# First chunk of a bilinear recommender: the sixth block of embeddings gathered by GpSimd instead of picked by TensorE

**Trace summary.** The page is one execution under the profiler, slowest core; times in us unless marked ns, Lnnn a source line. Parts: engine busy times, 40 slices in busy tenths (PEclk is TensorE's granted clock), DMA queues, the critical chain, the costliest instruction groups (busy, mean ns, idle before and its releaser), DMA issues.

```text
span 568.6 us, 6900 instructions
## 1 busy us (share of the span) xinstructions
PE 505.9 (89%) x2482; PEld 213.7 (38%) x2482; DVE 449.6 (79%) x418; ACT 74.1 (13%) x83; POOL 288.1 (51%) x296
## 2 busy tenths in 40 slices
PE   3838953999999999999999799999997999999973
PEld 1313321444444434444444344444443344444420
DVE  4748954787997988879979797878796888899852
ACT  3133230101002002010012012010110100000014
POOL 5777774477777777777777777773000000000000
PEclk9878875999999999999999999999999899999996
DMA  6454999536555586365557564564573662556800
GB/s 148 143 140 84 218 330 228 140 63 159 125 139 122 138 193 160 89 152 121 138 123 188 121 165 115 125 142 111 121 176 71 151 149 64 137 115 157 187 17 1
DMA packets 49295, 77.70 MB, mean 137 GB/s; under 512 B 14514, under 2 KB 22122, under 8 KB 48110
## 3 DMA queue, kind: packets, MB, share of 16 engines
q1 hardware_dynamic: 40046, 72.53, 52.1%
q0 software_dynamic: 9216, 4.74, 4.8%
HBM read 14.30 MB, written 0.01 MB: 25 GB/s over the span
## 4 chain that ended last, share of the span: by engine, by line
PE 75%; DVE 4%; DMA 2%; issue 2%; SPq 1%; ACT 1%; DVEq 0%
PE sums L534 42%; PE Y L520 28%; DVE Q L828 2%; PE sums L498 2%; PE Y L489 2%; DMA EV<-EV 1%; SPq L405 1%; PE Y L507 1%; PE Y L625 1%; DVE HL L809 1%; DMA stack<-HL 0%; PE Y L628 0%; ACT HL L742 0%; DVE a_stack L797 0%; DVE EV L803 0%
## 5 line engine op out<-in xcount | busy, mean ns | idle before, releaser
L828 DVE SCALAR_TENSOR_TENSOR Q<-Y,pair_bias,EV 128x1024 f32<-128x1024 f32 x264 | 324.5, 1278 | 68.0 <-PE Y L520 39.5
L476 POOL DMA_INDIRECT nat<-in_emb,xs x288 | 286.6, 995 | 98.9 <-issue 87.2
L534 PE MATMUL sums<-Q,mlpW 128*64 128x512 f32 x1104 | 260.3, 604 | 0.0
L520 PE MATMUL Y<-stack,pairW 128*128 128x512 f32 x624 | 177.4, 419 | 19.9 <-issue 10.9
L520 PEld LDWEIGHTS Y<-stack,pairW 128*128 128x128 f32 x624 | 109.7, 191 | 119.1 <-issue 79.2
L534 PEld LDWEIGHTS sums<-Q,mlpW 128*64 128x64 f32 x1104 | 70.8, 137 | 140.3 <-issue 127.9
L688 ACT CAST HL<-EV 128x1024 fp32r<-128x1024 f32 x24 | 25.0, 1048 | 183.2 <-DMA stack<-HL 149.9
L588 PE MATMUL Y<-HL,mlpW 125*32 125x512 bf16 x480 | 37.8, 446 | 4.7 <-DVE HL L779 4.7
L779 DVE TENSOR_SCALAR HL<-Q,H 125x2048 bf16<-125x2048 f16 x48 | 33.7, 758 | 9.7 <-PE Y L588 9.7
L809 DVE TENSOR_TENSOR HL<-EV,HL 128x1024 fp32r<-128x1024 f32 x24 | 29.2, 1215 | 1.1 <-ACT HL L688 1.1
L661 ACT COPY EV<-Y 128x1024 f32<-128x1024 f32 x12 | 12.2, 1015 | 134.2 <-PE Y L489 119.9
(11 more groups left out here) (54 smaller groups left out, 90.7 us busy)
## 6 DMA issues: line engine op xcount, KB each, us to landing
stack<-HL SPq DMA_DIRECT2D x368, 128.0 KB
mix<-EV SPq DMA_DIRECT2D x24, 256.0 KB, 3.8
nat<-in_emb,xs POOLq DMA_INDIRECT x288
mlpW<-in_mlp_weights SPq DMA_DIRECT2D x3, 1088.0 KB, 11.7
EV<-EV SPq DMA_DIRECT2D x24, 128.0 KB, 2.5
mlpW<-in_emb SPq DMA_DIRECT2D x6, 500.0 KB
pairW<-Q SPq DMA_DIRECT2D x8, 320.0 KB, 6.7
pairW<-EV SPq DMA_DIRECT2D x8, 320.0 KB, 5.4
```

The costliest lines, as they stand in the source:

```text
L476: nc.gpsimd.indirect_dma_start(nat[:, nat_slot(J, n), t, r * E:(r + 1) * E], None, emb, bass.IndirectOffsetOnAxis(ap=xs[:, n * TB + t, f:f ...
L520: mm = nc.tensor.matmul(Y[slot][:, s, :], pairW[:, tile * PARTS:(tile + 1) * PARTS], stack[:, field_at(i, n)[1], s, :], start=(k == 0), st ...
L534: mm = nc.tensor.matmul(acc(n)[s * M1:(s + 1) * M1, :], mlpW[:, g, s, :], Q[:, where, s, :], start=(g == 0), stop=(g == NG - 1))
L828: nc.vector.scalar_tensor_tensor(out=Q[:, at % Q_SLOTS, :, :], in0=Y[slot][:], scalar=pair_bias[:, g:g + 1], in1=second, op0=ALU.add, op1= ...
```

**Starting point.**

| | before |
|---|---|
| median of 3 runs | 568.91 us (568.27 to 569.59) |
| the profiled execution: its time, its span | 570.39 us, 568.6 us |
| TensorE busy (matmul) | 505.9 us, 89% |
| VectorE (DVE) busy | 449.6 us, 79% |
| GpSimd (POOL) busy | 288.1 us, 51% |
| ScalarE (ACT) busy | 74.1 us, 13% |
| first pair product starts | 94.50 us |
| TensorE busy from 110 to 545 us | 424.75 us of 435 |

**Computes.**

```python
B, F, E, VOCAB = (2048, 24, 32, 1000)          # samples, fields, width, rows per field
...
e = emb[x + OFFSETS]                            # B x 24 x 32, rows of a table of 24,001 x 32
z = e.mean(axis=2)
a = relu(z @ se_w1.T)
A = relu(a @ se_w2.T)
v = e * A[:, :, None]
# 276 pairs (i, j), for e and for v: (t_i @ bl_W[p] + bl_b[p]) * t_j
concat_p = concatenate([_bilinear(e, bl_W, bl_b), _bilinear(v, bl_W, bl_b)], axis=1)
h = _bn_relu(concat_p @ w1 + b1, g1, be1)       # 64 wide, statistics over the batch
h = _bn_relu(h @ w2 + b2, g2, be2)              # 32 wide
return sigmoid((h @ w3 + b3).squeeze(1))
```

**Patch.** Only five blocks of the first chunk are picked; their tables, matrices of ones and zeros, and spread indices are made as before. For the sixth block GpSimd computes the row numbers of the first chunk's last four fields (`first_names`) and issues 16 indirect gathers in front of those of chunk 1. TensorE transposes the gathered rows into the same buffer in which the sixth block was picked. The numbering of the `nat` buffers and of the waits on them moves by one block, and the loads of `mlpW` wait for five blocks at most.

```diff
--- before.py
+++ after.py
@@ -28,6 +28,7 @@
 
 
 PICK = 8
+PICKED = 5
 PART_SLOTS = 2
 HOT_SLOTS = 4
 SPREAD_SLOTS = 2
@@ -243,6 +244,7 @@
 
         xs = sb("xs", [PARTS, B // PARTS, F], I32)
         field_base = sb("field_base", [PARTS, F], I32)
+        first_names = sb("first_names", [PARTS, TB, FIELDS_PER_BLOCK], I32)
         row_numbers = sb("row_numbers", [PARTS, PICK], I32)
         stats1 = sb("stats1", [PARTS, 4 * 6])
         stats2 = sb("stats2", [2 * M2, NCH * 6])
@@ -262,9 +264,9 @@
         spare_ev = EV[:, 6:9, :, :].rearrange("p j s b -> p (j s b)")[0:VP, WP:]
         spare_hl = HL[:].rearrange("p j s k b -> p (j s k b)")
         spare_q = Q[:].rearrange("p k s b -> p (k s b)")[0:VP, WP:]
-        tables = [spare_mlp[:, k * TABLE:(k + 1) * TABLE] for k in range(NB)]
-        rests = [spare_mlp[:, (NB + k) * TABLE:(NB + k + 1) * TABLE] for k in range(PART_SLOTS)]
-        lows_at = (NB + PART_SLOTS) * TABLE
+        tables = [spare_mlp[:, k * TABLE:(k + 1) * TABLE] for k in range(PICKED)]
+        rests = [spare_mlp[:, (PICKED + k) * TABLE:(PICKED + k + 1) * TABLE] for k in range(PART_SLOTS)]
+        lows_at = (PICKED + PART_SLOTS) * TABLE
         lows = [spare_mlp[:, lows_at:lows_at + TABLE // 2].bitcast(BF16), spare_ev[:, 0:TABLE // 2].bitcast(BF16)]
         hots = [spare_hl[0:VP, k * HOT // 2:(k + 1) * HOT // 2].bitcast(BF16) for k in range(HOT_SLOTS)]
         spread_x = [spare_q[:, k * HOT // 2:(k + 1) * HOT // 2].bitcast(F16) for k in range(SPREAD_SLOTS)]
@@ -308,7 +310,7 @@
         x_in, base_done, idx_done = sem("x_in"), sem("base_done"), sem("idx_done")
         names_done, names_ready, x_floated, pick_ready = sem("names_done"), sem("names_ready"), sem("x_floated"), sem("pick_ready")
         x_rows_done, x_turned_ready = sem("x_rows_done"), sem("x_turned_ready")
-        table_in = [sem(f"table_in{J}") for J in range(NB)]
+        table_in = [sem(f"table_in{J}") for J in range(PICKED)]
         rest_done, parts_ready = sem("rest_done"), sem("parts_ready")
         spread_done, spread_ready = sem("spread_done"), sem("spread_ready")
         hot_ready, hot_used = sem("hot_ready"), sem("hot_used")
@@ -336,10 +338,10 @@
 
         def gathered_through(J, n):
 
-            return (((n - 1) * NB + J) // NAT_BLOCKS + 1) * GATHERS
+            return ((n * NB + J - PICKED) // NAT_BLOCKS + 1) * GATHERS
 
         def nat_slot(J, n):
-            return ((n - 1) * NB + J) % NAT_BLOCKS
+            return (n * NB + J - PICKED) % NAT_BLOCKS
 
         mlp_groups = [range(c * NG // MLP_PIECES, (c + 1) * NG // MLP_PIECES) for c in range(MLP_PIECES)]
         block = ctx.enter_context(nc.Block())
@@ -360,7 +362,7 @@
             load_table(1)
             sp.dma_start(w_low, pair_weights).then_inc(w_in, 16)
             sp.dma_start(up_raw, up).then_inc(up_in, 16)
-            for J in range(2, NB):
+            for J in range(2, PICKED):
                 load_table(J)
             sp.dma_start(gate_down[:].rearrange("p j r -> p (j r)"), down).then_inc(down_in, 16)
             sp.dma_start(pair_bias[:], biases).then_inc(bias_in, 16)
@@ -387,7 +389,7 @@
             for c in range(MLP_PIECES):
 
                 last = (mlp_groups[c].stop * 2 * M1 - 1) // TABLE
-                sp.wait_ge(hot_used, PICK * (last + 1 if last < NB else NB))
+                sp.wait_ge(hot_used, PICK * min(last + 1, PICKED))
                 load_mlp(c)
             sp.dma_start(vec1[:], vectors1).then_inc(vectors_in, 16)
             sp.dma_start(vec2[:], vectors2).then_inc(vectors_in, 16)
@@ -463,27 +465,33 @@
             later = xs[:, TB:, :]
             nc.gpsimd.tensor_tensor(later, later, field_base[:].unsqueeze(1).to_broadcast([PARTS, B // PARTS - TB, F]),
                                     ALU.add).then_inc(idx_done, 1)
-            pool.wait_ge(idx_done, 1)
-
-            for n in range(1, NCH):
-                for J in range(NB):
-                    m = (n - 1) * NB + J - NAT_BLOCKS
+            named = slice(PICKED * FIELDS_PER_BLOCK, F)
+            nc.gpsimd.tensor_tensor(first_names[:], xs[:, 0:TB, named],
+                                    field_base[:, named].unsqueeze(1).to_broadcast([PARTS, TB, FIELDS_PER_BLOCK]),
+                                    ALU.add).then_inc(idx_done, 1)
+            pool.wait_ge(idx_done, 2)
+
+            for n in range(NCH):
+                for J in range(0 if n else PICKED, NB):
+                    m = n * NB + J - PICKED - NAT_BLOCKS
                     if m >= 0:
-                        pool.wait_ge(t_done, m // 2 + 1)
+
+                        pool.wait_ge(t_done, 1 if m == 0 else (m - 1) // 2 + 2)
                     for t in range(TB):
                         for r in range(FIELDS_PER_BLOCK):
                             f = FIELDS_PER_BLOCK * J + r
                             nc.gpsimd.indirect_dma_start(
                                 nat[:, nat_slot(J, n), t, r * E:(r + 1) * E], None, emb,
-                                bass.IndirectOffsetOnAxis(ap=xs[:, n * TB + t, f:f + 1], axis=0)
+                                bass.IndirectOffsetOnAxis(ap=xs[:, n * TB + t, f:f + 1] if n else first_names[:, t, r:r + 1],
+                                                          axis=0)
                             ).then_inc(gathered[nat_slot(J, n)], 16)
 
 
         @block.tensor
         def _(pe):
-            def fill_rows(k, slot, n):
-
-                for J in (2 * k, 2 * k + 1):
+            def fill_rows(blocks, slot, n):
+
+                for J in blocks:
                     pe.wait_ge(gathered[nat_slot(J, n)], gathered_through(J, n))
                     for t in range(TB):
                         mm = nc.tensor.transpose(Y[slot][:, J % 2, t * PARTS:(t + 1) * PARTS],
@@ -540,7 +548,7 @@
                 if kind == "group":
                     fill_products(k, slot, n)
                 elif kind == "rows":
-                    fill_rows(k, slot, n + 1)
+                    fill_rows((2 * k, 2 * k + 1), slot, n + 1)
                 else:
                     fill_gates(k, slot, n + 1)
 
@@ -579,7 +587,7 @@
                     pe.wait_ge(en_ready, 1)
                 parts = (upper(tables[J]), upper(rests[J % PART_SLOTS]), lows[J % PART_SLOTS])
                 for k in range(PICK):
-                    if k % 4 == 0 and J + 1 < NB:
+                    if k % 4 == 0 and J + 1 < PICKED:
                         spread_rows(2 * (J + 1) + k // 4)
                     pe.wait_ge(hot_ready, J * PICK + k + 1)
                     for a, part in enumerate(parts):
@@ -596,7 +604,10 @@
             spread_rows(1)
             for k in range(NPAIR):
                 pick_rows(2 * k)
-                pick_rows(2 * k + 1)
+                if 2 * k + 1 < PICKED:
+                    pick_rows(2 * k + 1)
+                else:
+                    fill_rows((2 * k + 1,), 0, 0)
                 if k == 0:
                     pe.wait_ge(down_in, 16)
                 else:
@@ -643,9 +654,9 @@
 
             def take_rows(k, slot, n):
                 if n == 0:
-                    act.wait_ge(hot_used, 2 * PICK * (k + 1))
-                else:
-                    act.wait_ge(t_done, (n - 1) * NPAIR + k + 1)
+                    act.wait_ge(hot_used, PICK * min(2 * k + 2, PICKED))
+                if n or k == NPAIR - 1:
+                    act.wait_ge(t_done, (n - 1) * NPAIR + k + 2 if n else 1)
                 for J in (2 * k, 2 * k + 1):
                     if n == 1 and J < 4:
 
@@ -692,7 +703,7 @@
                 nc.scalar.activation(half_sums(n), acc(n)[M1:2 * M1, :], ACT.Identity, bias=vec1[M1:2 * M1, 0:1]
                                      ).then_inc(halves_moved, 1)
 
-            for J in range(NB):
+            for J in range(PICKED):
                 if J == 3:
                     act.wait_ge(w_in, 16)
                     nc.scalar.copy(w_high, w_low).then_inc(hi_w, 1)
@@ -702,8 +713,7 @@
                 take_spread(2 * J + 1)
                 if J == 3:
                     take_rows(0, 0, 0)
-                if J == 5:
-                    take_rows(1, 1, 0)
+            take_rows(1, 1, 0)
             take_rows(2, 0, 0)
             hidden(0)
             high(0, 0)
@@ -768,11 +778,11 @@
                 nc.vector.tensor_tensor(lows[J % PART_SLOTS], rest, upper(rest), ALU.subtract).then_inc(parts_ready, 1)
 
             cut_table(0)
-            for J in range(NB):
+            for J in range(PICKED):
                 dve.wait_ge(spread_ready, 2 * (J + 1))
                 for k in range(PICK):
                     at = J * PICK + k
-                    if k == 4 and J + 1 < NB:
+                    if k == 4 and J + 1 < PICKED:
                         cut_table(J + 1)
                     if at >= HOT_SLOTS:
                         dve.wait_ge(hot_used, at - HOT_SLOTS + 1)
```

**Forecast.** The prediction took the kernel to be bound by its transfers until the first product matmul, with gate_down queued behind the last table. Sum: 568.9 - 5.2 + 0.7 = 564.4 us, between 561.5 and 567.0.

**Outcome.** The kernel now needs 0.53% less time.

Over 20 runs each, the changed kernel took 567.93 us (563.75 to 570.47) and the kernel before 570.51 us (568.27 to 574.69): a ratio of 0.9947, 95% interval 0.9929 to 0.9966, or 3.0 us less (1.9 to 4.1). The three runs of before that were known beforehand are among its 20, and their median is 1.6 us lower. The medians of the 20 runs differ by 2.6 us.

The account below looks back on a forecast made before the run.

Parts of the forecast that it names:

- the queue holds the first stage: Until the first product matmul: transfers were said to bound the kernel; the sixth table's removal brings that matmul to about 89.5.
- the 5 us of picks: First stage, sixth block: picks of 5 us and the DVE work were said not to be what ends this stage.
- the wait for gate_down behind the last table: Before block 2's picks: matmul idle 9.57 us until 40.96; all up to the first product was said to hang on it.
- the gain at the front: From gate_down's wait to the first product: everything was to move 5.2 us earlier, the product from 94.50 to about 89.5.
- one table's share, 5.2 us: Transfer queue before gate_down: three tables and gate_down landed between 25.3 and 40.9, about 5.2 us each; one leaves.
- what reaches the end: First product to kernel end: of the 5.2 us gained, all but 0.7 us was to remain, giving 564.4 us.
- the slack of the gathers: Last transposes, moving from 407.7 to near 402.5: the 16 us of slack was to shrink to 2.
- took off 0.7 us: Last transposes: allowance of 0.7 us off the gain, as landing of the last gathered rows may eat the 2 us slack.
- near 400: GpSimd, issue of the last gather: 16 more gathers add 20.8 us, the 11.5 us wait vanishes, so issued near 400.
- GpSimd's wait of 11.5 us: GpSimd's gather chain: this wait should vanish; if it stayed, last gather near 411 and the time about 573 us.

**Why the prediction had the direction right and the size wrong.**

**The cause.** The kernel became 3.0 us faster (1.9 to 4.1) because the sixth table left the transfer queue ahead of gate_down, the 9 KB of gate weights for which TensorE waits before it picks block 2 (blocks count from 0). In the profiles the first pair product came 7.2 us earlier and the span was 4.2 us shorter. Part of the 7.2 us was lost because the 16 gathers that replaced the picks made GpSimd's chain of 304 gathers the one that TensorE's last transposes wait for: 16 gathers more on top cost 20.1 us in the profile, and leaving out the last 16 took the time from 0.9947 to 0.9896 of the kernel before.

**Right: the queue holds the first stage, the picks do not.** The prediction said that the 5 us of picks and VectorE's work of the sixth block are off the path, and that the wait for gate_down behind the last table is on it. With the sixth table still loaded, and the block still gathered, the ratio was 1.0008 (0.9981 to 1.0035): the gain was gone. With only gate_down moved ahead of the tables and all six blocks picked it was 0.9852 (0.9808 to 0.9896): the gain was larger.

**Too small, by up to 2 us: the gain at the front.** The prediction took one table's share, 5.2 us, and carried it through unchanged to the first product at 89.5 us. In the changed kernel's profile the wait itself ended 5.8 us earlier (40.96 to 35.14). The low half of the pair weights, with which the filling of `pairW` starts, moved by 7.1 us (47.92 to 40.78), and the first product by 7.2 us (94.50 to 87.28). The extra 1.3 us came in the picks between. TensorE's idle time ahead of them fell from 9.57 to 2.24 us, and the clock that it was granted was higher: the following windows of the kernels before and after (busy us by engine and instructions, PEclk, DMA share, GB/s) show it. Before:

```profile
41.00:47.00 6.00, 6.00 (x50) 1.94 (x50) 2.69 (x3) 1.01 (x1) 4.74 (x5) 0.50 0.18 34
```

After:

```profile
35.00:41.00 6.00, 5.86 (x60) 2.26 (x64) 5.32 (x7) 1.29 (x2) 4.76 (x5) 0.72 0.57 120
41.00:47.00 6.00, 5.65 (x98) 2.06 (x86) 6.00 (x6) 2.67 (x3) 5.11 (x3) 1.00 0.42 87
```

In the six microseconds after the wait TensorE had been granted the lower level, 1.2 GHz (0.50), throughout; now it had 0.72 of full speed and then the upper level, 2.4 GHz. This profile is the best of three with the same front: with 16 gathers more on top the first product came at 87.78, and without the last 16 at 89.36, only 5.1 us earlier than before, as forecast.

**Wrong: what reaches the end.** This is the step that failed. The prediction did see that the slack of the gathers would shrink to about 2 us, took off 0.7 us for them, and put at nothing whatever else happens between the first product and the end. In the profiles 3.0 of 7.2 us did not reach the end.

At the last transposes, 2.2 us were gone. The gathers ended where the prediction said (399.7 us against "near 400"); their rows arrived 2.6 us later, at 402.3. GpSimd's wait of 11.5 us for TensorE is gone from the trace, so nothing that it shows ties this time to the start of the products. In this execution the last transposes could not start more than 5.0 us earlier than before (407.7 to 402.7), whatever was won at the front. A margin of 2 us between two chains, neither known to a microsecond, is no margin.

The wait itself was only 1.4 us, because TensorE had lost time before it. Around 310 us it was 8.2 us ahead of the kernel before (317.78 to 309.59; 1.0 of it won near 200 us, where VectorE waited 1.1 us for a transfer in place of 2.1), at the transposes of the fifth block 6.6. Between them it waits 1.8 us for a stack and 1.3 us for VectorE, in both kernels nearly alike; but then it was granted the lower clock in the kernel after and not before. Timeline and window before:

```profile
317.78 2.79 PE L534 MATMUL sums<-Q,mlpW 128*64 128x512 f32 x12
322.29 1.16 PE L520 MATMUL Y<-stack,pairW 128*128 128x512 f32 x4 [1.72 <-DMA stack<-HL]
...
325.52 2.79 PE L534 MATMUL sums<-Q,mlpW 128*64 128x512 f32 x12
...
323.80:327.20 3.40, 2.35 (x10) 0.93 (x12) 3.40 (x4) 0.00 (x0) 2.74 (x3) 1.00 0.90 213
```

After:

```profile
309.59 2.80 PE L542 MATMUL sums<-Q,mlpW 128*64 128x512 f32 x12
314.21 1.17 PE L528 MATMUL Y<-stack,pairW 128*128 128x512 f32 x4 [1.82 <-DMA stack<-HL]
...
317.85 3.86 PE L542 MATMUL sums<-Q,mlpW 128*64 128x512 f32 x12
...
316.60:320.00 3.40, 3.30 (x8) 1.27 (x10) 2.45 (x4) 0.00 (x0) 2.49 (x4) 0.50 0.90 215
```

Two other runs lost time at the same place, without waiting for rows: without the last gathers, a lead of 6.1 us became 3.2 (granted clock 0.50 from 317.8 to 324.6), and with gate_down moved forward 9.2 became 6.2 (0.51 from 314.9 to 321.8). In the changed kernel the cap at 402.3 hides this loss: without it TensorE would have reached the last transposes 1.6 us earlier and, by these times, waited about 3.0 us there, an estimate.

Behind the transposes another 0.8 us went. In both kernels TensorE waits 3.72 us for a stack near 435 to 440 us and is then granted 0.50 for 6.8 us, but after the change more of its work fell into that stretch: 12 contractions took 5.12 us there (from 438.20) in place of 4.33 (from 443.17). And the part of the time that lies outside the span is 0.5 us longer: 1.8 us in the profiled execution of before and in each of its 17 runs beside the experiments, 2.2 to 2.3 in each of the 20 runs after. What fills it no trace shows.

So two terms were too small and nearly cancelled at the last transposes, which is luck: 7.2 less 2.2 is 5.0 us, where 5.2 less 0.7, or 4.5, were forecast. What took the gain of this pair of executions below the forecast, to 3.7 us, came behind them, 0.8 and 0.5 us, and stood in no term. Over all runs 3.0 us were left.

**What stays open.** The profiled execution shows a wait of only 1.4 us for the gathers, less than the 2.9 us (0.6 to 5.2) by which the runs without the last 16 gathers were better; only one execution of each kernel has a trace. The hidden 1.6 us would explain it; 0.4 us of it lie outside the span, which is no wait for rows (2.3 us in the changed kernel, 1.8 without these gathers). Neither was tested by itself. The first product of one and the same front came at 87.28 to 89.36, so that the front gain differs from execution to execution as well. Why the clock fell behind that wait for a stack in the four profiles with early products, and not in the two with late ones (before, and with the sixth table still loaded), is not shown.

**The range.** The predicted 564.4 us stood on a median of 568.91 us from three runs; the 20 runs of before gave 570.51. That is 1.6 us of the 3.5 us between 564.4 and 567.93. The rest, 1.9 us, is the gain: these medians differ by 2.6 us where 4.5 were forecast.

**How a table's load holds up a small one.** While tables loaded, from 25.4 to 28.6 us in the kernel before, the mean share of the 16 DMA engines was 0.40 at 130 GB/s; the gathers' queue took 0.08 of them from 15 to 34 us. The Trainium skill's page DMA: Bandwidth & Descriptors (Why a DMA increments its semaphore by 16 and not by 1) says that a transfer is split over the largest number of DMA engines, up to 16, that divides the size of the slowest dimension of both sides; for a table on 125 partitions that would be 5, or 0.31 of 16, an estimate by that rule. The trace agrees, with 0.40 less 0.08. The 9 KB of gate_down landed 12.3 us after the start of its issue, behind the tables. The Trainium skill's same page (Queues, rings and completion order) says that each DMA engine takes the descriptors of a queue in ring order. The 12.3 us agree with that; no run here looked at single rings.

**What to carry to other kernels.**

Before work is moved off an engine, find the transfer that ends the stage's wait and what lies in front of it in its queue: a 9 KB load moved ahead of four tables gave 8.5 us, where taking a whole block of work away gave 3.0. Where work moves to an engine with slack, compute when its last item is ready and when the consumer will ask for it after the gain, as two times, and take the later one; a gain that eats the slack stops there. And do not carry a gain at the front to the end unread: follow the same instruction through both traces, from wait to wait. Here that showed losses near 317 and 440 us for which the sum had no term.

**What was unexpected of the hardware.**

A shorter wait paid twice: when TensorE's idle time before the picks of block 2 fell from 9.57 to 2.24 us, the granted clock in the six microseconds after the wait rose from 0.50 to 0.72, and 48 pick matmuls took 4.36 us in place of 5.20. Three more traces lie between: after 8.04 us of idle time 0.59, after 5.55 us 0.62, after 4.58 us 0.60. The same short wait can cost a stretch at the lower clock in one execution and nothing in another: 1.7 to 1.9 us for a stack were followed by 0.50 in four of six traces and by 1.00 in two. Stack transfers issued 13.1 us earlier were used only 7.2 us earlier. What lay ahead of them in the queue, to the last small vector (which released ScalarE at 92.80 before and at 85.94 after), moved by 6.9 us only; that this held them back fits the order of the queue and was not tested by itself.
